# Latent attention with two sets of scores: by query for the row maximum, by key with the maximum as two rows of the product

## The chip, the core and the metric

The kernel runs on one core of a Trainium2 chip: a tensor engine (PE: matrix products into eight PSUM banks, with a queue of its own for loading the stationary operand), a vector engine (DVE), a scalar engine (ACT), GpSimd (POOL) and SyncE (SP), each with its own instruction queue in program order, tied together by semaphores; DMAs are issued from the queues of SP, POOL and ACT. The metric is the device time of one execution in microseconds, as a median of runs. A profiled execution gives each instruction's start and duration, and PEclk, the clock that PE was granted as a share of its full speed (1.00 is 2.4 GHz, 0.50 is 1.2 GHz).

## What is computed

The program is a chain of eight layers on 1024 tokens of 256 features, each followed by a residual and a layer norm. The change is in the fifth, a causal attention with a latent of 64 features, 16 heads of 16 features (8 without and 8 with a rotary turn), 2 sequences of 512 tokens:

```python
def _L2_attn_ref(x, W_kvD, W_qD, W_kU, W_vU, W_qU, W_rk, W_rq, W_o):
    ...
    kv_d = lin(x, W_kvD)
    q_d = lin(x, W_qD)
    k_c = lin(kv_d, W_kU)
    q_c = lin(q_d, W_qU)
    v = lin(kv_d, W_vU)
    k_r = rope_interleaved(lin(x, W_rk))
    q_r = rope_interleaved(lin(q_d, W_rq))
    ...
    scores = jnp.einsum('bqhd,bkhd->bhqk', q, k) * scale
    causal = jnp.tril(jnp.ones((T, T), dtype=bool))
    scores = jnp.where(causal[None, None], scores, -jnp.inf)
    probs = jax.nn.softmax(scores, axis=-1)
    attn = jnp.einsum('bhqk,bkhd->bqhd', probs, v).reshape(B, T, C)
    return lin(attn, W_o)
```

## The kernel before

All of it is in `latent_attention`. PE first makes the latent (L1859), the rotary parts (L1867, L1877), the parts without rotation (L1875) and V (L1884), in two halves of the tokens (one sequence each). ACT and DVE split keys and queries into a high and a low part of fewer bits (`parts`), so that products in the fast type add up to full precision. DMAs then carry the 16 feature rows of a pair of heads from `parts` to `k_feat` (SP, L1832) and, for each of its heads alone, to `q_own` (POOL, L1839; one set by ACT), where the rows of the other head are zero. Four blocks of 32 rows (high and low of both, in all four combinations) make up the 128 contraction rows of one product, which gives the scores.

A unit is one head of one sequence; four units are a pair of heads, and there are 32 units. `scores` (L1889) makes, for each of four query tiles, one product of 128 queries by 128 to 512 keys into banks 0 to 3 (L1910) and adds the causal mask to its last 128 columns by a product with the identity (L1912). `maxima` (DVE, L2059) takes the negative row maximum, `exps` (ACT, L2003) the exponentials with that as bias, into `probs`. `causal_transposes` (PE, L1387) turns the ten 128 by 128 blocks into banks 4, 5 and 7, from where ACT (L2013, L2015) and DVE (L2082) copy them to `probs_t`. After four units `attend` (L1926) multiplies them with V and, in the same product, with ones, so that bank 6 holds context and row sums; DVE takes the reciprocals of the bank in four pieces, spread over three units (`invert`, L2067), and multiplies (`context`, L2073). The two sequences' products of `attend` sit in two halves of the array's columns.

PE's order by hand is: scores of unit n + 1, then (each fourth time) `attend` of the pair before, then the transposes of unit n. `attend` waits until `context` of the pair before it has read bank 6 (`ctx_read`). SP also issues the loads for the next layer (`nxt.load`, L510 to L519) after the staging of pairs 0 and 1; POOL does four pieces of the next layer's scaling (`nxt.scale_up`, L527, L529) between its DMAs.

## Time and profile before

| | us |
|---|---|
| median of 3 runs | 1629.24 |
| lowest, highest | 1626.26, 1629.35 |
| span of the profiled execution | 1624.8 |

The profiled execution is one more run of the same program; its span goes from its first to its last instruction, and the runs' times also hold what lies around that, here 4.4 us between the span and the median. Over the whole span the page gives PE 1501.2 us busy (92%), DVE 1059.6 (65%), ACT 870.4 (54%) and POOL 507.7 (31%). A busy time counts an instruction from its start to its end; on PE these overlap, so that how long a step takes is read from the starts of two following steps, not from durations. A name and a time in square brackets at the end of a row tell how long the engine had been idle before it and who let it go.

### The profile page before, as it was taken

How to read it: one execution, taken by the hardware profiler on the slowest of the kernel's cores; microseconds unless marked ns; L12 is line 12 of the kernel's file. 1: busy time of each engine (PE TensorE's matmuls, PEld its weight loads, DVE VectorE, ACT ScalarE, POOL GpSimd, SP SyncE). 2: the span in 40 equal slices, each digit the busy share in tenths (PEclk: the TensorE clock that was granted, in tenths of full speed). 3: DMA queues.
4: the chain of work that ended last, by engine and by line, in shares of the span. 5: the costliest groups of instructions: out<-in, count | busy, mean ns of one | idle time of the engine just before them, and what ended most of it. 6: DMA issues, size and time to landing. Idle time of an engine off the chain costs nothing. (4 is left out here: it accounts for less than half of the span.)

```text
span 1624.8 us, 27445 instructions
## 1 busy us (share of the span) xinstructions
PE 1501.2 (92%) x9589; PEld 1244.6 (77%) x9589; DVE 1059.6 (65%) x2023; ACT 870.4 (54%) x1959; POOL 507.7 (31%) x570
## 2 busy tenths in 40 slices
PE   9799989999999999998788879899999999996987
PEld 7578878788889788887456648678888888875966
DVE  3675456566565554445567764578888888887975
ACT  4433346565565433334466635466666666665734
POOL 0145435254253064453756244011111111101300
PEclk9799999999999999999899979999999999998999
DMA  4321110000001363320465330100000000001000
GB/s 155 105 71 52 52 53 21 20 0 19 0 0 41 113 156 104 93 75 1 89 87 63 37 72 1 56 20 21 10 10 19 19 10 10 19 1 54 2 1 27
DMA packets 70178, 71.51 MB, mean 44 GB/s; under 512 B 26104, under 2 KB 59224, under 8 KB 70096
## 3 DMA queue, kind: packets, MB, share of 16 engines
q1 hardware_dynamic: 64672, 64.73, 14.6%
q0 software_dynamic: 4448, 4.14, 2.3%
q10 hardware_dynamic: 976, 1.57, 0.3%
q8 instruction: 48, 0.79, 0.2%
q14 instruction: 34, 0.28, 0.1%
HBM read 59.77 MB, written 1.21 MB: 38 GB/s over the span
## 5 line engine op out<-in xcount | busy, mean ns | idle before, releaser
L2471 ACT ACTIVATE diff_att_probs<-psum,diff_att_neg_max 128x512 f32<-128x512 f32 x256 | 174.7, 697 | 28.2 <-DVE diff_att_neg_max L2535 28.2
L2535 DVE TENSOR_REDUCE diff_att_neg_max<-psum 128x2 f32<-128x1024 f32 x128 | 153.2, 1218 | 26.4 <-PE psum L2361 26.4
L1447 POOL TENSOR_TENSOR gqa_att_probs<-gqa_att_probs,gqa_att_inv_sum 128x128 f32<-128x128 f32 (+3 forms) x128 | 88.3, 722 | 158.0 <-DVE gqa_att_inv_sum L1581 158.0
L2382 PE MATMUL psum<-x_feat,diff_att_mixed_t 128*128 128x128 f32 x1024 | 125.3, 276 | 0.9 <-ACT diff_att_mixed_t L2477 0.8
L2382 PEld LDWEIGHTS psum<-x_feat,diff_att_mixed_t 128*128 128x128 f32 x1024 | 122.1, 193 | 4.6 <-issue 1.9
L553 POOL TENSOR_TENSOR ahead_w_hi<-ahead_w,ahead_zeros 128x512 fp32r<-128x512 f32 x16 | 16.7, 1041 | 277.4 <-DMA ahead_w<-in_L_attn_Wv 277.3
L1542 ACT ACTIVATE gqa_att_probs<-psum,gqa_att_neg_max 128x128 f32<-128x128 f32 (+3 forms) x128 | 66.5, 526 | 55.2 <-DVE gqa_att_neg_max L1575 55.2
L1068 POOL TENSOR_TENSOR top_scaled<-top_scaled,top_wb 128x512 f32<-128x512 f32 x48 | 65.3, 1366 | 84.6 <-DVE top_scaled L1044 78.6
L2547 DVE SCALAR_TENSOR_TENSOR diff_att_mixed<-diff_att_probs,diff_att_ratio 128x512 f32<-128x512 f32 x128 | 87.7, 748 | 1.1
L1044 DVE TENSOR_TENSOR top_scaled<-top_gate,psum 128x512 f32<-128x512 f32 x48 | 32.9, 687 | 77.5 <-PE psum L101 55.7
L1839 POOL DMA_DIRECT2D mla_att_q_own<-mla_att_parts x136 | 69.3, 518 | 44.8 <-PE psum L1912 44.2
L1018 ACT ACTIVATE top_gate<-psum 128x512 f32<-128x512 f32 x48 | 28.6, 597 | 101.0 <-PE psum L101 101.0
L2003 ACT ACTIVATE mla_att_probs<-psum,mla_att_neg_max 128x128 f32<-128x128 f32 (+3 forms) x128 | 65.1, 531 | 30.5 <-DVE mla_att_neg_max L2059 21.2
L2368 PE MATMUL psum<-ident,diff_att_mixed 128*128 128x128 f32 x512 | 70.7, 281 | 9.0 <-DVE diff_att_mixed L2547 6.8
L99 PE MATMUL psum<-x_hi,top_w_hi 128*128 128x512 f32 x192 | 76.6, 399 | 0.0
L100 PE MATMUL psum<-x_lo,top_w_hi 128*128 128x512 f32 x192 | 76.2, 397 | 0.0
L101 PE MATMUL psum<-x_hi,top_w_lo 128*128 128x512 f32 x192 | 76.1, 397 | 0.0
L2477 ACT ACTIVATE diff_att_mixed_t<-psum 128x512 f32<-128x512 f32 x128 | 71.1, 626 | 6.8 <-PE psum L2368 6.8
L2368 PEld LDWEIGHTS psum<-ident,diff_att_mixed 128*128 128x128 f32 x512 | 57.2, 142 | 18.0 <-DVE diff_att_mixed L2547 6.8
L1602 DVE TENSOR_TENSOR gqa_att_pt_lo<-psum,gqa_att_pt_hi 128x384 fp32r<-128x384 f32 (+1 forms) x96 | 54.5, 596 | 17.9 <-ACT gqa_att_pt_hi L1564 17.9
L1068 POOL TENSOR_TENSOR golden_scaled<-golden_scaled,golden_wb 128x512 f32<-128x512 f32 x32 | 49.3, 1554 | 50.2 <-DMA golden_wb<-golden_w_dram 27.8
L1910 PE MATMUL psum<-mla_att_k_feat,mla_att_q_own 128*128 128x128 f32 (+3 forms) x128 | 47.6, 428 | 17.7 <-ACT mla_att_probs L2003 12.5
(482 smaller groups left out, 4880.4 us busy)
## 6 DMA issues: line engine op xcount, KB each, us to landing
top_wb<-top_w_dram SPq DMA_DIRECT2D x16, 384.0 KB, 4.1
golden_wb<-golden_w_dram SPq DMA_DIRECT2D x8, 512.0 KB, 4.6
top_wb<-top_w_dram SPq DMA_DIRECT2D x16, 256.0 KB, 4.2
mla_att_q_own<-mla_att_parts POOLq DMA_DIRECT2D x104, 32.0 KB, 3.8
ahead_w_nat<-in_L_ffn_w SPq DMA_DIRECT2D x16, 192.0 KB, 3.1
ahead_w_nat<-in_L_ffn_v SPq DMA_DIRECT2D x16, 192.0 KB, 4.4
top_down_w<-in_L_ffn_w SPq DMA_DIRECT2D x1, 3072.0 KB, 12.4
mla_att_k_feat<-mla_att_parts SPq DMA_DIRECT2D x48, 64.0 KB, 5.5
```

The source lines that it names most:

```text
L99: nc.tensor.matmul(out, s_hi, m_hi, start=start, stop=False)
L100: nc.tensor.matmul(out, s_hi, m_lo, start=False, stop=False)
L101: return nc.tensor.matmul(out, s_lo, m_hi, start=False, stop=stop)
L1068: self.nc.gpsimd.tensor_tensor(self.scaled[:, q % self.scaled_slots, cols], self.scaled[:, q % self.scaled_slots, cols], self.wb[:, self.w ...
L1447: last = nc.gpsimd.tensor_tensor(tile, tile, inv_sum[:, s, qt:qt + 1].to_broadcast([P, (qt + 1) * P]), ALU.mult)
L1839: eng.dma_start(q_own[to:to + 8, p % 2, j, cols].bitcast(F32), parts[at_row:at_row + 8, 1, kind, Q_PARTS[part], cols].bitcast(F32)).then_i ...
L2368: last = nc.tensor.transpose(bank[4 + kt % 2][:, qt * P:(qt + 1) * P], mixed[:, u % 2, qt, kt * P:(kt + 1) * P], ident[:])
L2382: last = nc.tensor.matmul(bank[6][:, qt * P:(qt + 1) * P], mixed_t[:, u % 2, kt, qt * P:(qt + 1) * P], v_tok[:, head, b * QT + kt, :], sta ...
L2471: last = nc.scalar.activation(probs[:, qt, m, :], bank[2 * (qt % 2) + m], ACT.Exp, bias=neg_max[:, qt, m:m + 1], accum_out=row_sum[:, qt, ...
L2477: nc.scalar.activation(mixed_t[:, u % 2, kt, :], bank[4 + kt % 2], ACT.Copy).then_inc(t_read, 1)
L2535: nc.vector.tensor_reduce(neg_max[:, qt, :], psum[:, 2 * (qt % 2):2 * (qt % 2) + 2, :], AX.X, ALU.max, negate=True).then_inc(maxed, 1)
L2547: last = nc.vector.scalar_tensor_tensor(mixed[:, u % 2, qt, :], probs[:, qt, 1, :], ratio[:, qt:qt + 1], probs[:, qt, 0, :], ALU.mult, ALU ...
```

## The change

The scores are made twice. `max_fill` makes them as before with the queries on the output's partitions, two heads ahead of their use, in two banks (4 and 5) in turn, five fills of 512 columns per head for both sequences together; DVE takes the maxima from there (`maxima`), splits the sixteen columns of maxima of a head (two sequences, four tiles, high and low) in `split_shift`, PE turns them into sixteen rows (`turn_shift`, bank 7), ACT copies these to `shift_rows`, and an SP DMA lays them as two rows of 1024 into `q_own` (`stage_shift`). `score_fill` then makes the scores with the keys on the partitions, from 98 contraction rows: 96 of features and two of maxima against ones in `k_feat`; the result has the maximum already taken off, in banks 0 to 3 in turn. ACT's exponentials take no bias, are 512 columns wide and write `probs_t` directly. The transposes, their copies and `probs` are gone. The parts are three instead of four (low by low is left out), staged by one DMA for both kinds of features, in three slots instead of two; queries of the second head of a pair go by POOL, of the first by SP. `attend` is called per head, one head behind; the order of PE in a step of the main loop is five times a score fill and a maximum fill, then `attend` of the head before, then `turn_shift`. `invert` takes the whole bank in one instruction and stands with `context` between the maxima of odd heads. V's product for all tokens comes after both halves' projections, and `read_v` after both halves' parts. `nxt.load` goes from SP to POOL, and the four `scale_up` pieces to its last four pairs.

```diff
--- before
+++ after
@@ -1768,22 +1768,23 @@
...
+    K_PARTS, Q_PARTS = (HIGH, LOW, HIGH), (HIGH, HIGH, LOW)
+    STACK = TILE * len(K_PARTS)
+    SHIFTED = STACK + 2
+    SLOTS, AHEAD, RING, MAX_RING = 3, 2, 4, 2
...
+    MAX_FILLS = [[(0, 3, 0)], [(0, 2, 0), (0, 0, 3 * P)], [(1, 3, 0)], [(1, 2, 0), (1, 0, 3 * P)], [(0, 1, 0), (1, 1, 2 * P)]]
+    FILLS = [[(0, 0, 0)], [(0, 1, 0), (0, 3, 3 * P)], [(1, 0, 0)], [(1, 1, 0), (1, 3, 3 * P)], [(0, 2, 0), (1, 2, 2 * P)]]
+    NF = len(FILLS)
...
+            k_feat = at.sb("k_feat", [P, SLOTS, T], F32R)
+            q_own = at.sb("q_own", [P, SLOTS, PAIR, T], F32R)
...
+            probs_t = at.sb("probs_t", [P, 2, NF * HALF])
...
+            shift_parts = at.sb("shift_parts", [P, 2, 2 * BATCH * QT], F32R)
+            shift_rows = at.sb("shift_rows", [2 * BATCH * QT, 2, P], F32R)
...
+            def stage_k(eng, p, cols, made):
+                for part, kept in enumerate(K_PARTS):
+                    eng.dma_start(k_feat[part * TILE:(part + 1) * TILE, p % SLOTS, cols].bitcast(F32),
+                                  parts[p * HD:(p + 1) * HD, 0, :, kept, cols].bitcast(F32)).then_inc(made, 16)
...
+            def stage_q(eng, p, j, cols, made):
...
+                for part, kept in enumerate(Q_PARTS):
...
+                    eng.dma_start(q_own[to:to + HD, p % SLOTS, j, cols].bitcast(F32),
+                                  parts[own:own + HD // 2, 1, :, kept, cols].bitcast(F32)).then_inc(made, 16)
...
+                def stage_shift(n):
+                    sp.wait_ge(shift_copied, n + 1)
+                    sp.dma_start(q_own[STACK:SHIFTED, n // PAIR % SLOTS, n % PAIR, :].bitcast(F32),
+                                 shift_rows[:, n % 2, :].bitcast(F32)).then_inc(shift_staged[n % 2], 16)
...
-                nxt.load(sp)
...
+                stage_k(sp, 1, everything, staged[1])
+                stage_q(sp, 1, 0, everything, staged[1])
+                for n in range(AHEAD):
+                    stage_shift(n)
+                stage_k(sp, 2, everything, staged[2])
+                stage_q(sp, 2, 0, everything, staged[2])
+                for n in range(HEADS - AHEAD):
+                    stage_shift(n + AHEAD)
+                    p = n // PAIR + SLOTS
+                    if n % PAIR and p < PAIRS:
+                        wait_slot(sp, p)
+                        stage_k(sp, p, everything, staged[p % SLOTS])
+                        stage_q(sp, p, 0, everything, staged[p % SLOTS])
...
+                def max_fill(n, i):
...
+                    out = bank[RING + g % MAX_RING]
...
+                        pe.wait_ge(maxed, g - MAX_RING + 1)
...
+                        pe.wait_ge(v_read, NT)
...
+                    for b, qt, at_col in MAX_FILLS[i]:
+                        queries, keys = b * SEQ + qt * P, (qt + 1) * P
+                        nc.tensor.matmul(out[:, at_col:at_col + keys], q_own[0:STACK, p % SLOTS, j, queries:queries + P],
+                                         k_feat[0:STACK, p % SLOTS, b * SEQ:b * SEQ + keys], start=True, stop=False)
+                        last = nc.tensor.matmul(out[:, at_col + qt * P:at_col + keys], env.identb[:], env.causal[:], start=False, stop=True)
+                    last.then_inc(max_made, 1)
...
+                def turn_shift(n):
+                    pe.wait_ge(shift_split, n + 1)
...
+                    nc.tensor.transpose(bank[7][0:2 * BATCH * QT, 0:P], shift_parts[:, n % 2, :].bitcast(F32), env.ident[:]).then_inc(shift_turned, 1)
...
+                def score_fill(n, i):
...
+                    out = bank[g % RING]
...
+                        pe.wait_ge(exped, g - RING + 1)
...
+                    if i == 0:
+                        pe.wait_ge(shift_staged[n % 2], (n // 2 + 1) * 16)
+                    for b, kt, at_col in FILLS[i]:
+                        keys, queries = b * SEQ + kt * P, SEQ - kt * P
+                        nc.tensor.matmul(out[:, at_col:at_col + queries], k_feat[0:SHIFTED, p % SLOTS, keys:keys + P],
+                                         q_own[0:SHIFTED, p % SLOTS, j, keys:(b + 1) * SEQ], start=True, stop=False)
+                        last = nc.tensor.matmul(out[:, at_col:at_col + P], env.causal[:], env.identb[:], start=False, stop=True)
+                    last.then_inc(scores_made, 1)
...
+                def attend(n):
...
+                    pe.wait_ge(exped, (n + 1) * NF)
+                    if p and j == 0:
                         pe.wait_ge(ctx_read, p)
...
-                    causal_transposes(nc, env, lambda qt: probs[:, n % 2, qt, :], t_made)
-                attend(PAIRS - 1, UNITS)
+                    for kt in range(QT):
+                        for b in range(BATCH):
...
+                            mm = nc.tensor.matmul(bank[6][WIDE * b:WIDE * (b + 1), kt * P:SEQ], v_pad[:, b * QT + kt, n, :],
+                                                  probs_t[:, n % 2, chunk:chunk + SEQ - kt * P],
+                                                  start=j + kt == 0, stop=j + kt == PAIR - 1 + QT - 1)
+                    mm.then_inc(valued, 1)
...
+                for i in range(NF):
+                    max_fill(0, i)
+                for i in range(2):
+                    max_fill(1, i)
+                turn_shift(0)
+                for i in range(2, NF):
+                    max_fill(1, i)
+                turn_shift(1)
+                for n in range(HEADS):
+                    for i in range(NF):
+                        score_fill(n, i)
+                        if n + AHEAD < HEADS:
+                            max_fill(n + AHEAD, i)
+                    if n:
+                        attend(n - 1)
+                    if n + AHEAD < HEADS:
+                        turn_shift(n + AHEAD)
+                attend(HEADS - 1)
...
+                nc.gpsimd.memset(k_feat[STACK:SHIFTED].bitcast(F32), 1.0).then_inc(k_filled, 1)
...
-                        nxt.scale_up(pool, p - 2)
...
+                    stage_q(pool, 0, 1, half_cols(half), second_staged)
+                for p in range(1, SLOTS):
+                    stage_q(pool, p, 1, everything, pool_staged[p])
+                nxt.load(pool)
+                for p in range(SLOTS, PAIRS):
+                    wait_slot(pool, p)
+                    stage_q(pool, p, 1, everything, pool_staged[p % SLOTS])
+                    if p >= PAIRS - 4:
+                        nxt.scale_up(pool, p - (PAIRS - 4))
...
+                def copy_shift(n):
+                    act.wait_ge(shift_turned, n + 1)
...
+                    nc.scalar.activation(shift_rows[:, n % 2, :], bank[7][0:2 * BATCH * QT, 0:P], ACT.Copy).then_inc(shift_copied, 1)
...
+                for n in range(AHEAD):
+                    copy_shift(n)
+                for n in range(HEADS):
...
+                        act.wait_ge(valued, n - 1)
+                    for i in range(NF):
...
+                        act.wait_ge(scores_made, g + 1)
+                        nc.scalar.activation(probs_t[:, n % 2, i * HALF:(i + 1) * HALF], bank[g % RING], ACT.Exp).then_inc(exped, 1)
+                    if n + AHEAD < HEADS:
+                        copy_shift(n + AHEAD)
...
+                for slot in range(SLOTS):
+                    nc.vector.memset(q_own[:, slot].bitcast(F32), 0.0).then_inc(zeroed, 1)
...
-                def invert(p, chunks):
+                def maxima(n, i):
...
+                    source = bank[RING + g % MAX_RING]
+                    dve.wait_ge(max_made, g + 1)
...
+                        last = nc.vector.tensor_reduce(neg_max[:, s, b * QT + qt::QT][:, 0:count],
+                                                       source.rearrange("p (b k) -> p b k", b=count), AX.X, ALU.max, negate=True)
...
+                        for b, qt, at_col in MAX_FILLS[i]:
+                            last = nc.vector.tensor_reduce(neg_max[:, s, b * QT + qt:b * QT + qt + 1], source[:, at_col:at_col + (qt + 1) * P],
+                                                           AX.X, ALU.max, negate=True)
+                    last.then_inc(maxed, 1)
...
+                def split_shift(n):
...
+                    dve.wait_ge(maxed, (n + 1) * NF)
...
+                    nc.vector.tensor_copy(shift_parts[:, s, 0:count], neg_max[:, s]).then_inc(shift_rounded, 1)
+                    dve.wait_ge(shift_rounded, n + 1)
...
+                                            ALU.subtract).then_inc(shift_split, 1)
...
+                def invert(p):
+                    dve.wait_ge(valued, PAIR * p + PAIR)
...
-                    for i in chunks:
-                        nc.vector.reciprocal(inv[:, i * P:(i + 1) * P], bank[6][:, i * P:(i + 1) * P]).then_inc(inverted, 1)
...
+                    nc.vector.reciprocal(inv[:], bank[6]).then_inc(inverted, 1)
...
+                def context(p, b):
...
+                    if b == 0:
+                        dve.wait_ge(inverted, p + 1)
+                    return nc.vector.tensor_tensor(ctx[to:to + TILE, p // 4, b * SEQ:(b + 1) * SEQ], bank[6][b * WIDE:b * WIDE + TILE],
+                                                   inv[b * WIDE + TILE:(b + 1) * WIDE, :], ALU.mult)
...
+                for n in range(AHEAD):
+                    for i in range(NF):
+                        maxima(n, i)
+                    split_shift(n)
+                for n in range(HEADS):
+                    p = (n - PAIR - 1) // PAIR if n % PAIR and n > PAIR else None
+                    for i in range(NF):
+                        if n + AHEAD < HEADS:
+                            maxima(n + AHEAD, i)
+                        if p is not None and i == 1:
+                            invert(p)
+                        elif p is not None and i == 2:
+                            context(p, 0)
+                        elif p is not None and i == 3:
+                            context(p, 1).then_inc(ctx_read, 1)
+                    if n + AHEAD < HEADS:
+                        split_shift(n + AHEAD)
+                invert(PAIRS - 1)
+                context(PAIRS - 1, 0)
+                context(PAIRS - 1, 1).then_inc(ctx_read, 1)
...
```

## Rows read from the trace of the kernel before

**Rows 1.** Busy time by stretch: length, engines (instructions), PEclk, DMA share, GB/s.

```profile
770.40:791.00 20.60, 20.60 (x57) 10.60 (x57) 12.91 (x21) 8.22 (x19) 19.91 (x23) 1.00 0.18 36
791.00:822.10 31.10, 18.57 (x90) 14.21 (x88) 14.44 (x30) 15.70 (x39) 19.40 (x39) 0.73 0.80 140
...
839.10:856.10 17.00, 14.97 (x104) 10.58 (x105) 13.02 (x27) 11.77 (x24) 11.05 (x19) 1.00 0.51 62
```

**Rows 2.** PE's timeline over a pair: start us, us, engine, line.

```profile
839.11 4.53 PE L1926 MATMUL psum<-mla_att_probs_t,mla_att_v_pad 128*64 128x512 f32 x32 [0.68 <-DVE ahead_ctx L2073]
...
856.10 4.53 PE L1926 MATMUL psum<-mla_att_probs_t,mla_att_v_pad 128*64 128x512 f32 x32 [0.68 <-DVE ahead_ctx L2073]
...
860.56 1.31 PE L1387 MATMUL psum<-ident,mla_att_probs 128*128 128x128 f32 x10
...
861.62 0.31 PE L1910 MATMUL psum<-mla_att_k_feat,mla_att_q_own 128*128 128x128 f32 x1
...
862.36 0.47 PE L1910 MATMUL psum<-mla_att_k_feat,mla_att_q_own 128*128 128x512 f32 x1
862.68 0.23 PE L1912 MATMUL psum<-causal,identb 128*128 128x128 bf16 x1
862.74 1.26 PE L1387 MATMUL psum<-ident,mla_att_probs 128*128 128x128 f32 x10
```

**Rows 3.** Groups by line and shape, 822.1 to 941.6, DVE then ACT.

```profile
L2082 DVE COPY mla_att_probs_t<-psum 128x384 f32<-128x384 f32 x28 | 15.4, 552 | 30.1 <-PE psum L1387 30.1
...
L2059 DVE TENSOR_REDUCE mla_att_neg_max<-psum 128x1 f32<-128x512 f32 x27 | 18.4, 682 | 0.1
...
L2059 DVE TENSOR_REDUCE mla_att_neg_max<-psum 128x1 f32<-128x384 f32 x27 | 14.8, 548 | 0.1
...
L2059 DVE TENSOR_REDUCE mla_att_neg_max<-psum 128x1 f32<-128x128 f32 x26 | 6.3, 243 | 0.2
...
L2003 ACT ACTIVATE mla_att_probs<-psum,mla_att_neg_max 128x512 f32<-128x512 f32 x27 | 18.6, 687 | 0.7 <-DVE mla_att_neg_max L2059 0.2
```

**Rows 4.** DVE's timeline: four maxima in a row, and the stage's end.

```profile
855.99 1.69 DVE L2059 TENSOR_REDUCE mla_att_neg_max<-psum 128x1 f32<-128x128 f32 x4
...
947.95 3.39 DVE L2067 RECIPROCAL mla_att_inv<-psum 128x128 f32<-128x128 f32 x4 [6.45 <-PE psum L1926]
951.38 1.39 DVE L2073 TENSOR_TENSOR ahead_ctx<-psum,mla_att_inv 32x512 f32<-32x512 f32 x2
```

**Rows 5.** Busy time by stretch: the last pair's value products.

```profile
941.60:945.00 3.40, 3.35 (x10) 1.40 (x12) 0.00 (x0) 0.00 (x0) 0.00 (x0) 0.51 0.00 0
```

**Rows 6.** PE's timeline: V product, a unit at half clock, last value products.

```profile
780.78 1.89 PE L1884 MATMUL psum<-ahead_w_t,mla_att_latent 128*128 128x256 f32 x8
...
815.87 0.45 PE L1910 MATMUL psum<-mla_att_k_feat,mla_att_q_own 128*128 128x128 f32 x1 [3.38 <-issue]
...
817.92 2.34 PE L1387 MATMUL psum<-ident,mla_att_probs 128*128 128x128 f32 x10
...
941.65 6.20 PE L1926 MATMUL psum<-mla_att_probs_t,mla_att_v_pad 128*64 128x512 f32 x32 [1.83 <-DVE ahead_ctx L2073]
```

**Rows 7.** Timelines of DVE, ACT and SP in the projections and start-up.

```profile
771.08 1.76 DVE L2026 MEMSET mla_att_q_own<- 128x2048 f32 x1 [0.49 <-issue]
...
791.51 1.47 DVE L2053 TENSOR_TENSOR mla_att_parts<-mla_att_probs,mla_att_parts 128x512 fp32r<-128x512 f32 x2
...
792.16 1.44 ACT L1981 ACTIVATE mla_att_v_pad<-psum 128x128 f32<-128x128 f32 x8
...
780.27 24.63 SPq L1832 DMA_DIRECT2D mla_att_k_feat<-mla_att_parts  x32
```

**Rows 8.** DMA issues, 778 to 800 and 830 to 900: KB, us to landing.

```profile
mla_att_k_feat<-mla_att_parts SPq DMA_DIRECT2D x30, 32.0 KB, 2.3
...
mla_att_k_feat<-mla_att_parts SPq DMA_DIRECT2D x32, 64.0 KB, 5.3
```

250 lines of the change are left out of this document (82 added, 168 removed).

## The prediction

> **What bounds the kernel now.** I read four views in this order: busy time by stretch, to find the stage and its parts; the tensor engine's (PE's) timeline over one pair of heads; the vector engine's (DVE's) and scalar engine's (ACT's) groups by shape; and the DMA landings. The stage that changes begins at 770.4 us and falls into projections, in which PE is always busy, a start-up of 31.1 us in which PE is busy for 18.57 at a mean clock of 0.73, a steady part, and a tail [rows 1]. The reader should see in the steady part that no engine is full: of 17.0 us PE is busy 14.97, DVE 13.02, ACT 11.77. Its period is the distance of two value products of a pair, 839.11 to 856.10, so 17.0 us per pair and 8.5 per head [rows 2]. PE's share per pair is 4.46 (value products, 856.10 to 860.56), four score units of 1.12 (861.62 to 862.74) and four sets of transposes of 1.06 (860.56 to 861.62): 13.2 us [rows 2]. The other 3.8 are short hand-overs: score to maximum to exponential to transpose.
>
> **PE's work.** Per head (two old units) the transposes go, 2 x 1.06 = 2.12, and a second set of scores comes, 2 x 1.12 = 2.24 [rows 2]. The eight products and eight masks have the widths of the old ones; 96 or 98 contraction rows instead of 128 I cost at nothing, since no row shows a product with fewer rows; the bounds are -0.1 and +0.3 per head (a tenth of the added set, either way, and a little more for loads). A whole bank (512 columns) takes 0.38 (862.36 to 862.74), a bank of two pieces (2.24 - 2 x 0.38)/3 = 0.49 [rows 2]. So a step of the new loop is 4.48 of interleaved fills, 2.23 of value products and 0.11 for the one small transpose (1.06/10): 6.82, against 6.6 before. PE gains nothing.
>
> **ACT and DVE work.** ACT loses the copies and does five exponentials of 0.687 per head [rows 3] instead of eight of mixed widths: about 3.4 + a small copy, far from full. DVE loses the 0.552 copies; its maxima stay at about 0.68 a bank, 3.2 per head back to back (four in a row took 1.69 [rows 4]), and two tiny split operations come, together 0.4 (estimate; no row here has their shape, and between 0.2 and 0.8 all lies beside PE). The reciprocal over a bank, four pieces in 3.39 [rows 4], becomes one instruction; I keep 3.35. Two context products are 1.39 [rows 4].
>
> **Where the order decides.** In an odd step (heads 3, 5, ..., 13) DVE's queue is: maxima of fills 0 and 1, reciprocal, maximum 2, context, maximum 3, context, maximum 4. PE's fifth maximum fill needs maximum 2 (two banks in turn), and the value products behind it wait for both contexts. From the step's start: fill 0 of the maxima ends at 0.38 + 0.32 + 0.23 = 0.93 (0.32 to its mask's start, 862.36 to 862.68, and 0.23 for the mask [rows 2]), maximum 0 ends at 1.64; fill 1 ends at 1.93, its two maxima (0.548 and 0.243, 0.08 of it overlapped [rows 3]) at 2.66; reciprocal to 5.93; maximum 2 to 6.50; context to 7.1; maximum 3 to 7.75; context to 8.45. PE meanwhile has finished its other fills at 3.98, idles to 6.6, does the fifth fill to 7.1, idles to 8.5, then value products 2.23 and the transpose: the odd step is 10.85 us. An even step has no reciprocal: 6.82. Together **17.7 us per pair, against 17.0**: the wait on transposes is gone, and a wait on the reciprocal, once split in three and laid into gaps, takes its place.
>
> **The clock.** PE's granted clock falls where PE idles: it is 1.00 in the steady part and 0.73 on the mean of the start-up [rows 1]. The closest place is the last pair of value products: they waited 1.83 for the context, the clock was 0.51 from 941.6 to 945, and they took 6.20 instead of 4.53, a loss of 1.67 [rows 2, 5, 6]. The odd step has the same form, with more idling (2.6 and 1.4 around one fill). A score unit at half clock (1.2 GHz) takes 2.05 (815.87 to 817.92) instead of 1.12 [rows 2, 6], so a drop that outlasts the value products by two units costs up to 1.1 + 1.9 = 3.0; one that doesn't come costs 0. I take 2.0 per odd step, nearest to the 1.67, with some of the next fills. The Trainium skill (TensorE: Matmul & The Clock Gate, section "Why this matters for your kernels") warns of idle gaps longer than either of these two; by it the clock would hold, which is the first rival below. The 1.83 us row speaks against it.
>
> **Start-up.** The first half's V product (1.89 with its drain, 1.7 without) moves behind the second half of the projections, so the parts, last written at 791.51 + 1.47 = 792.98, are there at 791.3 [rows 6, 7]. V's copies, 1.44 for half of them from 792.16, come together from 790.4; with a hand-over to PE between the halves they end at 793.9, which frees the first maximum bank [rows 7]. SP queues 12 DMAs for pair 0, six of them after the second half's parts (790.6); at 24.63/32 = 0.77 each the last is issued at 795.2 and lands 2.3 later, 797.5 [rows 7, 8]. Head 0's remaining fills, at half clock, maxima, split, transpose and ACT's copy take some 5: the first shift DMA is issued at 802.5. It stands behind pair 1's six DMAs on SP's queue, beside POOL's staging and the next layer's loads, which the change moves from SP to POOL and ahead; I give it the 5.3 of a loaded queue, between 2.3 and twice 5.3 [rows 8]. First score fill: 807.8 (803 to 812). DVE clears three slots of q_own instead of one, 1.76 each [rows 7]: the two more lie beside the projections, where DVE is busy 12.91 of 20.60 and its first product waits for PE [rows 1]; uncovered they would cost 3.5. POOL's clear of two rows of k_feat is needed only by the first score fill. POOL's queue: staging of pairs 1 and 2, then the loads, then pair 3, needed two steps later; SP's queue: a shift row waits behind six staging DMAs only every other head, with at least one step to spare.
>
> **The sum.** Step 0, largely at half clock and without value products, 8.2 (4.48 full, 4 x 2.05 half, taken 6.8, and 1.4 for the last maximum and split): 816.0. Steps 1 and 2: 6.82 each: 829.7. Six odd steps of 10.85 and five even of 6.82: 928.9. Clock 6 x 2.0: 940.9. Heads 14 and 15 have no maximum fills: score fills 2.24 and value products of head 13 2.23, reciprocal and contexts 4.85 with hand-overs, the last two value products 4.46, reciprocal and contexts again 4.85: 18.6, and 1.7 for the clock as in the last pair of before: **961.2**. The stage ends at 951.38 + 1.39 = 952.77 now [rows 4], so +8.4 us. The profiled span is 1624.8, the median 1629.24; the 4.4 between lie around the program and stay. 1629.24 + 8.4 = **1637.6**. What follows the stage is unchanged.
>
> **The rivals.** (1) *The clock holds in the steady part.* For it: steady steps of before ran at 1.00 with PE busy 14.97 of 17.0, and PE would be busy 13.6 of 17.7 [rows 1]. Against: the 1.83 us row [rows 6]. The Trainium skill's page speaks for it, as told under the clock. It takes away 12.0 + 1.7: +8.4 - 13.7 = -5.3, 1624.0, faster. It decides at 5.3/7 = 0.76 us of loss per idle place: below that the change gains. (2) *The shift rows come late at each head.* The row must be split, transposed, copied, sent by DMA and landed within one step. For: landings of 5.3 with a loaded queue [rows 8]; against: six or more us of slack and two heads of lead. If even heads waited 3 us, 7 x 3 = 21: 1658. (3) *The start-up is what was dear:* it took 31.1 us before [rows 1], and with nine staging DMAs per pair instead of 24 (both kinds in one) the first score fill comes at 803 at full clock, about 6 less: 1631.5, hardly distinguishable. That the change doesn't do what it says isn't open: the transposes and copies are gone from the text.
>
> **How the numbers follow.** Forecast 0.50 (1631 to 1647); rival 1 0.27 (1617 to 1630); rival 2 0.06; rival 3 0.17 (1627 to 1636). A measurement of this kernel tells 0.2% (3.3 us) from nothing. Faster: most of rival 1, a little of rival 3, 0.27. Same: the rest of these and the forecast's lower edge, 0.19. Slower: 0.54. The range reaches from the middle of rival 1 to the forecast's upper bounds (start-up +4, clock +6): 1619 to 1650; the likeliest case alone is 1631 to 1647.
>
> **What would show it.** Right: an odd step near 11 to 13 us and an even one near 7 to 9; PE idle before the value products of even heads, released by DVE's context; the fifth maximum fill released by a maximum after the reciprocal; granted clock below 1.00 between 830 and 930; first score fill between 803 and 812. Wrong: a clock of 1.00 throughout the steady part; score fills waiting for a DMA; a pair well below 17 us, which would mean that the fills are cheaper than the old units or that the reciprocal doesn't hold PE up.

## The result and the profile after

| | before | after |
|---|---|---|
| time, median of 4 | 1628.72 us (1626.26 to 1629.35) | 1655.03 us (1653.52 to 1657.33) |
| ratio | | 1.0158, 95% interval 1.0142 to 1.0174 |
| forecast | | 1637.6, range 1619 to 1650 |
| span of the profiled execution | 1624.8 | 1655.6 |
| stage, first projection to last context product | 770.40 to 952.77: 182.4 | 774.76 to 982.51: 207.75 |

The change is slower by 26.3 us on the medians, and the time lies above the forecast's range. The stage grew by 25.4 us. The profiled execution of after is its longest of four (1657.33) and reached the stage 4.4 us later than that of before; the code up to there is the same, and the profiles below reach it between 768.8 and 774.3, so that part isn't the change's. Below, times are counted from the stage's start where the kernels are compared.

Busy time by stretch, kernel after: from the stage's start to the first score fill, steps 0, 1, 2, 3 and 4 (a step is a head), and the tail.

```profile
core 0: us, PE busy (x) PEld busy (x) DVE busy (x) ACT busy (x) POOL busy (x), PEclk, DMA share, GB/s
774.76:817.59 42.83, 30.17 (x90) 16.34 (x91) 25.97 (x43) 10.96 (x30) 24.68 (x28) 0.81 0.56 104
817.59:827.12 9.53, 8.34 (x33) 5.74 (x33) 3.92 (x9) 2.98 (x5) 0.00 (x0) 0.50 0.40 67
827.12:839.65 12.53, 12.53 (x49) 7.47 (x50) 3.92 (x9) 3.25 (x6) 1.67 (x3) 0.51 0.22 16
839.65:846.51 6.86, 6.86 (x51) 4.39 (x49) 3.89 (x9) 3.26 (x6) 0.00 (x0) 1.00 0.60 65
846.51:859.75 13.24, 9.78 (x52) 5.63 (x51) 8.31 (x12) 3.25 (x6) 4.39 (x5) 0.74 0.33 29
859.75:866.61 6.86, 6.86 (x52) 4.39 (x51) 3.89 (x9) 3.25 (x6) 0.00 (x0) 1.00 0.58 65
961.49:982.51 21.02, 13.58 (x83) 7.95 (x81) 9.46 (x6) 5.38 (x11) 0.00 (x0) 0.90 0.00 1
```

Steps 2 and 4 are PE alone: busy 6.86 of 6.86 at clock 1.00. The later even steps are like them but begin a little before the clock is back (6.97 to 7.15). An odd step takes 13.24 with PE busy for 9.78. The pair is 20.1 us (20.4 later on) against 17.0 [rows 1]. Steps 0 and 1 run at half clock, and in step 1 PE is busy for all 12.53 us of it.

The odd step, PE and then DVE (start us, us; in brackets the idle time before and its releaser):

```profile
853.10 0.58 PE L1928 MATMUL psum<-mla_att_k_feat,mla_att_q_own 96*128 96x256 f32 x1 [2.45 <-DVE mla_att_neg_max L2108]
...
855.28 4.54 PE L1970 MATMUL psum<-mla_att_probs_t,mla_att_v_pad 128*64 128x512 f32 x16 [1.01 <-DVE ahead_ctx L2136]
```

```profile
849.15 3.35 DVE L2130 RECIPROCAL mla_att_inv<-psum 128x512 f32<-128x512 f32 x1
852.42 0.63 DVE L2108 TENSOR_REDUCE mla_att_neg_max<-psum 128x1 f32<-128x512 f32 x1
853.07 0.68 DVE L2136 TENSOR_TENSOR ahead_ctx<-psum,mla_att_inv 32x512 f32<-32x512 f32 x1
853.68 0.73 DVE L2112 TENSOR_REDUCE mla_att_neg_max<-psum 128x1 f32<-128x384 f32 x2
854.45 0.69 DVE L2136 TENSOR_TENSOR ahead_ctx<-psum,mla_att_inv 32x512 f32<-32x512 f32 x1
```

DVE works without a gap from the reciprocal to the second context. PE waits 2.45 for the maximum behind the reciprocal and 1.01 for the second context (1.3 to 1.6 in later odd steps). Then the value products take 4.54, against 2.37 in an even step: half clock.

The start-up: the maximum fill that waits for the rows of q, ACT's copy of head 0's shift rows, the issue of their transfer on SP's queue, and the first score fill.

```profile
802.04 0.76 PE L1928 MATMUL psum<-mla_att_k_feat,mla_att_q_own 96*128 96x512 f32 x1 [2.50 <-DMA mla_att_q_own<-mla_att_parts]
...
807.10 0.27 ACT L2051 ACTIVATE mla_att_shift_rows<-psum 16x128 fp32r<-16x128 f32 x1 [8.67 <-PE psum L1939]
...
807.39 4.92 SPq L1850 DMA_DIRECT2D mla_att_q_own<-mla_att_shift_rows  x2
...
817.59 0.76 PE L1956 MATMUL psum<-mla_att_q_own,mla_att_k_feat 98*128 98x512 f32 x1 [6.25 <-DMA mla_att_q_own<-mla_att_shift_rows]
```

The transfer of 8 KB is issued at 807.39 and the fill that needs it starts at 817.59, 10.2 us later. The loads for the next stage, which the change moved to POOL's queue, are issued from 801.15 to 807.16 and land 10.5 to 15.8 us after issue, so they are under way in those microseconds. The quickest and the slowest of them (KB, us to landing):

```profile
x_raw<-in_L_ffn_w_up_q POOLq DMA_DIRECT2D x1, 1024.0 KB, 10.5
...
ahead_wo_t<-in_L_attn_W_o POOLq DMA_DIRECT2D x1, 256.0 KB, 15.8
```

### The profile page after: what moved, and what is told of

It reads as the page before. It is cut to its first block and busy times, and to the rows that moved or that the text cites. A ratio compares the mean times of both kernels' runs of the same rounds, so it can differ in the third digit from the quotient of the medians.

```text
span 1655.6 us, 27013 instructions
## 1 busy us (share of the span) xinstructions
PE 1519.9 (92%) x9541; PEld 1243.3 (75%) x9541; DVE 1053.8 (64%) x1985; ACT 828.0 (50%) x1863; POOL 460.0 (28%) x473
## 5 line engine op out<-in xcount | busy, mean ns | idle before, releaser
L2108 DVE TENSOR_REDUCE mla_att_neg_max<-psum 128x1 f32<-128x512 f32 (+1 forms) x48 | 32.8, 684 | 61.0 <-PE psum L1930 60.8
L1928 PE MATMUL psum<-mla_att_k_feat,mla_att_q_own 96*128 96x512 f32 (+3 forms) x128 | 51.7, 450 | 18.2 <-DVE mla_att_neg_max L2108 14.7
L2429 PE MATMUL psum<-diff_att_k_hi,diff_att_q_hi 64*128 64x512 f32 x256 | 59.6, 461 | 5.2 <-DVE diff_att_q_lo L2598 4.6
L1970 PE MATMUL psum<-mla_att_probs_t,mla_att_v_pad 128*64 128x512 f32 (+3 forms) x256 | 54.3, 585 | 10.9 <-DVE ahead_ctx L2136 10.9
## 6 DMA issues: line engine op xcount, KB each, us to landing
top_down_w<-in_L_ffn_w SPq DMA_DIRECT2D x1, 3072.0 KB, 12.3
```

## The experiments

Two questions: what makes the odd step 13.2 us, and where the 12.5 us that the start-up and steps 0 to 2 took beyond the forecast come from. A single time spreads too much for a few microseconds (the kernel before took 1623.6 to 1633.7 in eight runs), so the stage's length in the profile is shown beside it: from its first projection to the next stage's first product, 183.3 before and 208.7 after. Where a time is given with an interval, several runs stand behind it.

| run | stage us | time us | odd steps us | steps 0, 1 us |
|---|---|---|---|---|
| after | 208.7 | 1655.03 | 13.2 to 13.4 | 9.5, 12.5 |
| two banks and pieces | 168.4 | 1613.51 | 7.1 | 9.5, 12.1 |
| banks alone | 192.3 | 1636.02 | 12.15 and 11.15 | 9.5, 11.5 |
| pieces in the odd step | 207.3 | 1656.95 | 12.9 | 9.5, 12.8 |
| gaps filled | 193.1 | 1639.74 | 11.1 to 11.2 | 9.5, 12.5 |
| loads later | 205.7 | 1650.49 | 17.2 once, 13.1 to 13.3 | 9.5, 12.4 |
| start filled | 205.5 | 1653.84 | 13.2 to 13.4 | 7.6, 12.4 |
| 128 rows | 201.9 | 1650.48 | 13.2 to 13.4 | 7.8, 6.9 |
| 128 rows again | 205.5 | 1651.80 | 13.2 to 13.4 | 9.5, 9.6 |
| step 0 filled | 205.7 | 1652.11 | 13.1 to 13.4 | 11.9, 6.9 |
| four parts | 157.9 | 1602.95 | 7.1 | 9.5, 8.6 |
| four parts, start filled | 161.1 | 1602.14 | 7.1 | 9.5, 12.6 |
| the same with 96 and 98 rows | 162.0 | 1609.12 | 7.1 | 9.5, 12.0 |
| banks alone with 128 rows | 194.5 | 1643.33 | 11.0 to 12.2 | 9.5, 12.3 |

### The odd step: banks, pieces, both

Both together: the pairs' sums lie in two banks by turns, and the reciprocal is cut into four pieces over the odd and the even step.

```diff
-    SLOTS, AHEAD, RING, MAX_RING = 3, 2, 4, 2
+    SLOTS, AHEAD, RING, MAX_RING = 3, 2, 3, 2
+    CTX = (6, 3)
...
-                    if p and j == 0:
-                        pe.wait_ge(ctx_read, p)
+                    if p >= 2 and j == 0:
+                        pe.wait_ge(ctx_read, p - 1)
...
-                    nc.vector.reciprocal(inv[:], bank[6]).then_inc(inverted, 1)
+                    for i in chunks:
+                        nc.vector.reciprocal(inv[:, i * P:(i + 1) * P], bank[CTX[p % 2]][:, i * P:(i + 1) * P]).then_inc(inverted, 1)
...
+                            invert(p, (0,) if odd else (3,))
...
+                    if p is not None and odd:
+                        invert(p, (1, 2))
```

> The change with the context sums of the pairs in two banks by turns (the ring of scores goes from 4 banks to 3), so that the value products no longer wait for the contexts of the pair before, and with the reciprocal cut in four pieces that are spread over the odd and the even step between VectorE's maxima. Nothing is left out. The changed kernel's odd step takes 13.3 us: TensorE waits 2.45 us behind the 3.35 us reciprocal and 1.0 to 1.6 us behind the contexts, and its value products then run at half clock. Theory 1 (those two waits and the clock that they cost are all that parts the odd step from the even one): a pair takes 13.7 to 14.5 us instead of 20.2, the granted clock is 1.00 in the steady pairs, and the time falls by 6 times 5.7 to 6.5 us, to 1613 to 1622. Theory 2 (VectorE's sum of work is the bound, wherever it lies: 10.8 us in an odd step and 5.6 in an even one, 16.4 a pair): a pair takes 16.4 to 17 us with TensorE waiting for the maxima, time 1631 to 1637. Theory 3 (three score banks are too few for ScalarE): waits for the exponentials appear and a pair takes over 17 us.

Measured: 1613.51 us (1610.89 to 1615.72, 5 runs), ratio to before 0.9916 (0.9888 to 0.9943). Busy time by stretch, steps 3 and 4, and a piece of the reciprocal in DVE's timeline:

```profile
841.25:848.37 7.12, 7.07 (x51) 4.47 (x50) 5.64 (x12) 3.25 (x6) 2.55 (x4) 1.00 0.44 41
848.37:855.50 7.13, 7.08 (x52) 4.47 (x51) 6.31 (x13) 3.25 (x6) 1.85 (x2) 1.00 0.73 76
```

```profile
843.88 0.95 DVE L2132 RECIPROCAL mla_att_inv<-psum 128x128 f32<-128x128 f32 x1
```

A pair takes 14.25 us and PE is busy for 14.15 of it. Theory 1 holds, and with it the change's idea: freed of the two waits, scores made twice beat the kernel before. DVE's 11.95 of work in a pair (5.64 + 6.31) isn't the bound when it is spread, so theory 2 falls (its 16.4 was too high from the start: the change's own steps 3 and 4 show 8.31 + 3.89 = 12.20); three score banks are enough, so theory 3 falls.

Which part did it? The banks alone are the first part of the diff above, with the reciprocal whole in its old place. The pieces alone keep one bank and lie between the maxima of the odd step:

```diff
-                        if p is not None and i == 1:
-                            invert(p)
-                        elif p is not None and i == 2:
-                            context(p, 0)
-                        elif p is not None and i == 3:
-                            context(p, 1).then_inc(ctx_read, 1)
+                        if p is not None and i < QT:
+                            invert(p, i)
+                        if p is not None and i == 3:
+                            context(p, 0)
+                            context(p, 1).then_inc(ctx_read, 1)
```

> The change with the two context banks by turns alone (three score banks); the reciprocal stays whole, in its place between the first and second maximum group of the odd step. Nothing is left out. Theory 1 (the two waits add up, and the reciprocal keeps its own): the 2.45 us wait behind the reciprocal stays, the 1.0 to 1.6 us wait for the contexts goes; an odd step is 6.9 + 2.45 = 9.3 us if the clock holds through one gap, 11.7 if the gap alone costs the 2.4 us that the clock took; a pair 16.2 to 18.6, time 1630 to 1646. Theory 2 (the whole gain of the run with both parts is that of the banks, the cutting is idle): pair 14.2 us, time 1614 to 1618.

> The change with the reciprocal cut in four pieces laid between the maxima of the odd step, one context bank as before, so both contexts come behind the last piece. Nothing is left out. Theory 1 (VectorE's chain in the odd step is as long as before, and the value products wait for its end): waits of TensorE for the maxima get smaller and more in number, the wait for the contexts grows to 3 to 4.5 us, and the odd step stays at 12.5 to 14 us; time 1650 to 1660. Theory 2 (the long reciprocal as one instruction is the harm): the odd step falls to 9 to 10 us, time 1628 to 1635.

Banks alone, steps 3, 4, 5 by stretch; pieces alone, PE's two waits in step 3:

```profile
840.04:852.19 12.15, 9.70 (x51) 5.43 (x49) 8.31 (x12) 3.25 (x6) 4.40 (x5) 0.72 0.36 31
852.19:859.07 6.88, 6.88 (x52) 4.41 (x50) 3.89 (x9) 3.25 (x6) 0.00 (x0) 0.99 0.58 65
859.07:870.22 11.15, 8.70 (x52) 5.00 (x51) 8.41 (x12) 3.25 (x6) 4.48 (x5) 0.85 0.40 33
```

```profile
850.81 0.38 PE L1928 MATMUL psum<-mla_att_k_feat,mla_att_q_own 96*128 96x256 f32 x1 [0.21 <-DVE mla_att_neg_max L2108]
...
854.64 4.54 PE L1970 MATMUL psum<-mla_att_probs_t,mla_att_v_pad 128*64 128x512 f32 x16 [3.13 <-DVE ahead_ctx L2136]
```

Banks alone take away the wait for the contexts; the 2.45 behind the reciprocal stays (12.15 - 9.70), and that one gap still halves the clock: the step would be 9.3 (6.86 + 2.45) if the clock held, and is 11.15 or 12.15. Pieces alone gain nothing: the 2.45 becomes 0.21, the wait for the contexts 3.13 instead of 1.01, and the odd step keeps 12.9. Theory 1 holds in both runs. Neither part makes an odd step of 7 us; the two were only tried together with pieces moved into the even step, so how much of the last 4 us is the moving isn't parted.

### What the clock costs in the odd step

Products without use keep PE busy in the two gaps; DVE and ACT do what they did.

```diff
+                        held = n % PAIR and n > PAIR and n + AHEAD < HEADS and i == NF - 1
+                        if held:
+                            pe.wait_ge(exped, n * NF + NF - RING + 1)
+                            keep_busy(nc, env, bank[(n * NF + NF) % RING], 9)
                         if n + AHEAD < HEADS:
                             max_fill(n + AHEAD, i)
+                        if held:
+                            keep_busy(nc, env, bank[(n * NF + NF) % RING], 5)
```

> The change with idle-filling products on TensorE in the two gaps of each odd step from step 3 on (9 ahead of the held maximum fill, 5 ahead of the value products, into a score bank that is overwritten afterwards). VectorE's and ScalarE's work is unchanged and nothing is left out. Theory 1 (2.4 of the 6.4 us that an odd step takes over an even one is the clock, lost because TensorE idles twice within 4 us): the clock stays at 1.00, the value products take 2.4 us, and the odd step 10.8 to 11.3 instead of 13.3; time 1638 to 1645. Theory 2 (the clock falls for another reason, such as the fills' 96 and 98 rows): the odd step stays at 13 us or more; time 1652 to 1660.

Steps 3 and 4 by stretch:

```profile
845.25:856.32 11.07, 10.16 (x65) 5.80 (x63) 8.31 (x12) 3.25 (x6) 4.39 (x5) 1.00 0.39 34
856.32:863.19 6.87, 6.87 (x52) 4.40 (x51) 3.89 (x9) 3.25 (x6) 0.00 (x0) 1.00 0.59 65
```

The clock stays at 1.00, the value products take 2.37, the odd step 11.07 to 11.19, and the stage gets 15.6 us shorter. So of the 6.4 us that an odd step takes over an even one, 2.2 are the clock and 4.2 PE's waits on DVE's chain. Theory 1 holds. Filling recovers the clock alone, and leaves the kernel slower than before.

### The late shift rows

```diff
-                nxt.load(pool)
                 for p in range(SLOTS, PAIRS):
                     wait_slot(pool, p)
                     stage_q(pool, p, 1, everything, pool_staged[p % SLOTS])
+                    if p == SLOTS:
+                        nxt.load(pool)
```

> The change with one thing moved: the load of the next stage on POOL's queue is issued behind the staging of pair 3 instead of ahead of it. Nothing is left out. In the changed kernel the first score fill waited 6.25 us for the shift rows' transfer, which was issued at 807.4 us and landed at 817.5, while these loads held the DMA engines (share 0.97). Theory 1 (the transfer is late because it lies behind the loads): it lands in 3 to 5 us, and the first score fill comes 5 to 7 us sooner after the stage's start (36 to 38 instead of 42.8 us), with as much off the time, 1647 to 1651 us. Theory 2 (the transfer is slow for itself): it takes about 10 us as before and the fill stays at 42 to 43 us, time 1652 to 1657.

The issue of the transfer on SP's queue, then PE's first score fill and that of step 3 (the stage starts at 771.13).

```profile
804.03 4.92 SPq L1850 DMA_DIRECT2D mla_att_q_own<-mla_att_shift_rows  x2
...
807.81 0.77 PE L1956 MATMUL psum<-mla_att_q_own,mla_att_k_feat 98*128 98x512 f32 x1
...
839.80 0.77 PE L1956 MATMUL psum<-mla_att_q_own,mla_att_k_feat 98*128 98x512 f32 x1 [2.94 <-DMA mla_att_q_own<-mla_att_shift_rows]
```

The first fill comes 36.7 us after the stage's start instead of 42.8 and no longer waits: theory 1. But the loads meet another shift row where they now run, that of head 3 (a wait of 2.94), and step 3 takes 17.2: of 6.1 us gained 3.0 stay in the stage. With the loads at the head of POOL's queue (in the run with four parts below) the first fill stands at 37.0 and no later fill waits.

### Half clock through steps 0 and 1

Three guesses: PE idled too long before; fills of 96 and 98 rows don't raise the clock and fills of 128 do; or no fill does, whatever its rows. First the two single edits, filling ahead of step 0 (10 and 22 products), and zero rows up to 128 (shown for the score fill; the maximum fill is edited in the same way, and POOL clears the added rows of `k_feat`):

```diff
+                    if i == 1:
+                        pe.wait_ge(nope_low, 4)
+                        keep_busy(nc, env, bank[0], 10)
...
+                keep_busy(nc, env, bank[0], 22)
                 for n in range(HEADS):
```

> The change with idle-filling products added on TensorE in the start-up: 10 behind the second maximum fill of head 0 and 22 ahead of step 0, into a bank that is overwritten later. Nothing is left out. Theory 1 (steps 0 and 1 run at half clock because TensorE idled in the start-up): with the gap filled the first score fills run at full clock, steps 0 and 1 take 7 to 8 us each instead of 9.6 and 12.4, time 1648 to 1652. Theory 2 (the fills of the steps themselves can't hold the clock): it falls back to 0.50 within steps 0 and 1, which keep 9 to 12 us; time 1652 to 1658.

```diff
-                        nc.tensor.matmul(out[:, at_col:at_col + queries], k_feat[0:SHIFTED, p % SLOTS, keys:keys + P],
-                                         q_own[0:SHIFTED, p % SLOTS, j, keys:(b + 1) * SEQ], start=True, stop=False)
+                        nc.tensor.matmul(out[:, at_col:at_col + queries], k_feat[:, p % SLOTS, keys:keys + P],
+                                         q_own[:, p % SLOTS, j, keys:(b + 1) * SEQ], start=True, stop=False)
```

> The change with 128 contraction rows in each maximum and score fill instead of 96 and 98; the rows added hold zeros on the side of the keys, so the sums are the same. Nothing is left out. Steps 0 and 1 of the changed kernel ran at a granted clock of 0.50 to 0.52 though TensorE was busy. Theory 1 (TensorE had idled too long before them, and rows don't matter): the two steps take 9.6 and 12.4 us as before, the odd steps later 13.2 to 13.4, time 1652 to 1657. Theory 2 (fills that use fewer rows of the array don't raise the clock): steps 0 and 1 come to 7 to 8 us each, and the odd steps, whose value products ran at half clock, to 11 to 11.5; time 1636 to 1643.

Start filled: the first score fill, and by stretch from there on:

```profile
815.10 0.47 PE L1956 MATMUL psum<-mla_att_q_own,mla_att_k_feat 98*128 98x512 f32 x1 [1.14 <-DMA mla_att_q_own<-mla_att_shift_rows]
...
815.10:817.70 2.60, 2.60 (x17) 1.77 (x17) 1.36 (x3) 1.51 (x3) 0.00 (x0) 0.95 1.06 195
817.70:822.65 4.95, 3.76 (x17) 2.79 (x17) 2.56 (x7) 1.48 (x3) 0.00 (x0) 0.50 0.43 71
822.65:834.20 11.55, 11.55 (x43) 6.99 (x45) 3.93 (x9) 3.26 (x6) 1.66 (x3) 0.50 0.19 15
```

The clock is up when step 0 begins and falls within 2.6 us, though PE is busy in them; it then stays at 0.50 through a step 1 in which PE is busy for 11.55 of 11.55 us. So the long idling of the start-up isn't the whole cause. The filling still left a gap of 1.14 just ahead of step 0, and whether the fall is that gap's or the fills' isn't parted; a gap of 1.19 between steps 0 and 1 left the clock at 1.00 in two other runs (128 rows here, step 0 filled below). Theory 1 missed step 1 (12.4), theory 2 step 0 (7.6).

128 rows, by stretch: step 0 in two parts, cut where the clock rises, then step 1.

```profile
816.19:820.67 4.48, 4.48 (x17) 2.85 (x17) 1.45 (x3) 1.59 (x3) 0.00 (x0) 0.50 0.78 124
820.67:824.01 3.34, 2.15 (x19) 1.67 (x18) 2.48 (x6) 1.39 (x3) 0.00 (x0) 1.00 0.00 0
824.01:830.91 6.90, 6.90 (x49) 4.43 (x50) 3.89 (x9) 3.26 (x6) 1.67 (x3) 1.00 0.13 13
```

The clock rose in step 0, at 820.7, 7.9 us ahead of the first value products; the later odd steps kept their 13.2 to 13.4, so half of theory 2 missed. The rise looked like an answer and didn't repeat:

> The change with 128 contraction rows in each fill once more, for its time in several executions. Nothing is left out. In its first profile the clock rose in step 0 and step 1 took 6.9 us; in two other kernels with 128 rows it rose only with the value products. Theory 1 (128 rows bring the clock back earlier, always): step 1 6.9 us again, median 1647 to 1651 us. Theory 2 (the rows don't decide it): step 1 of 8 to 12.4 us in this profile, and a median of 1651 to 1656, not to be told from the change's 1655.0.

Here the clock rose at 831.4, 1.3 us ahead of the value products, and step 1 took 9.6; 1651.80 us (1647.90 to 1655.50, 4 runs), 1.0128 of before (1.0097 to 1.0159), against 1.0158 (1.0142 to 1.0174) for the change, as theory 2 had it. Two more kernels with 128 rows (below) saw no rise before the value products, one more did. The guess that remained, denser work among the fills:

```diff
                         score_fill(n, i)
+                        if n == 0:
+                            keep_busy(nc, env, bank[6], 4)
```

> The change with four idle-filling products of 128 rows and 512 columns behind each of the five score fills of step 0, into the context bank, which is overwritten later. Nothing is left out. In ten of twelve profiled kernels the clock stayed at 0.50 through all fills of steps 0 and 1 and rose 1.4 to 4.5 us after the first value products began. Theory 1 (fills alone, however busy TensorE is, mostly don't raise the clock, and denser work does, value products or filling): the clock rises within step 0, 3 to 6 us after the first score fill; step 0 then takes 11 to 13 us with the filling in it and step 1 6.9 instead of 12.4. Theory 2 (it is time since the start-up's gaps that counts, or the value products for themselves): the clock stays at 0.50 through step 0, which takes 17 to 19 us, and step 1 keeps 8 to 12.4.

Step 0 by stretch, cut where the clock rises, and step 1:

```profile
815.63:820.00 4.37, 4.15 (x13) 2.24 (x15) 0.69 (x1) 0.86 (x2) 0.00 (x0) 0.50 0.72 133
820.00:827.55 7.55, 6.36 (x41) 3.73 (x39) 3.24 (x8) 2.12 (x4) 0.00 (x0) 0.99 0.00 0
827.55:834.46 6.91, 6.91 (x49) 4.45 (x49) 3.90 (x9) 3.25 (x6) 1.68 (x3) 1.00 0.13 15
```

The clock rises 4.4 us after the first score fill, and step 1 takes 6.91. In all eight other profiles with 96 and 98 rows it rose 1.8 to 4.7 us after the first value products began (read from stretches of 1 us), never before. With 128 rows it rose before them in three of five (7.9, 2.5 and 1.3 us), after them in two. So fills alone mostly don't bring a fallen clock back; other products among them did, the value products in ten profiles and the filling in its one; and more rows may help. Which property of the filling did it (its rows, its type, its length) isn't parted, and what the chip counts isn't settled by these runs.

### The parts that help, together

Two banks, pieces over both steps, 128 rows (the edits above), and the loads at the head of POOL's queue:

```diff
             def _(pool):
+                nxt.load(pool)
                 nc.gpsimd.memset(v_pad[:], 0.0).then_inc(v_filled, 1)
...
-                nxt.load(pool)
                 for p in range(SLOTS, PAIRS):
```

> The change with four parts: two context banks by turns, the reciprocal in four pieces over odd and even step, 128 contraction rows in the fills (zeros beyond the 96 and 98), and the load of the next stage's data at the head of POOL's queue instead of behind the staging of pair 2. Nothing is left out. Expected if the parts add: pairs of 14.2 us at full clock as in the run with the first two parts; steps 0 and 1 in 7.8 and 6.9 us instead of 9.5 and 12.1; the first score fill 36 to 38 us after the stage's start instead of 43.9 and no later wait for shift rows. Stage of 155 to 158 us instead of 168.4, time 1600 to 1605. If the early loads hold up the staging of pairs 0 to 2 instead, the first score fill stays at 42 to 45 us and the time at 1606 to 1610.

By stretch: to the first score fill, steps 0, 1, 3; then the maximum fill that waits for the rows of q.

```profile
772.55:809.58 37.03, 29.89 (x91) 16.32 (x91) 25.98 (x43) 10.69 (x29) 27.23 (x29) 0.86 0.66 121
809.58:819.11 9.53, 8.34 (x33) 5.74 (x33) 3.92 (x9) 3.25 (x6) 0.00 (x0) 0.50 0.56 59
819.11:827.74 8.63, 8.63 (x50) 5.50 (x51) 3.92 (x9) 3.25 (x6) 1.61 (x3) 0.78 0.16 16
...
834.58:841.69 7.11, 7.04 (x51) 4.45 (x49) 5.64 (x12) 3.26 (x6) 2.55 (x4) 1.00 0.43 40
...
800.57 0.76 PE L1930 MATMUL psum<-mla_att_k_feat,mla_att_q_own 128*128 128x512 f32 x1 [3.25 <-DMA mla_att_q_own<-mla_att_parts]
```

1602.95 us (1601.53 to 1604.95, 4 runs), 0.9843 of before (0.9824 to 0.9862): faster than both kernels. Against the run with two banks and pieces the stage is 10.5 us shorter: 6.9 by the sooner first fill (43.9 to 37.0) and 3.5 by steps 0 and 1. Those two missed the 7.8 and 6.9 that were expected, and since the moment of the clock's rise differs between profiles, the 3.5 aren't shown to be the rows'. The early loads cost little at the start: the wait of a maximum fill for the rows of q grows from 2.50 to 3.25. Three runs beside it, on the rows and the filling once more (the filling is the first of the two edits shown for the start):

> The kernel with two context banks by turns, the reciprocal in pieces, 128 contraction rows and the early load, and with 10 idle-filling products on TensorE behind the second maximum fill of head 0, where it waits for the rows of q in the start-up. Nothing is left out. Without the filling its steps 0 and 1 took 9.5 and 8.6 us, at a granted clock of 0.50 until well into step 1. Theory 1 (a clock that is up stays up through fills of 128 rows): steps 0 and 1 take 7.5 to 7.8 and 6.9 us, the stage 154 to 155.5 instead of 157.9 us, time 1599 to 1602. Theory 2 (the wait for the shift rows between the maxima and step 0 takes the clock down anyway): steps 0 and 1 keep 17 to 18 us together, time 1602 to 1605.

> The same kernel with the fills' 96 and 98 rows as in the change, not 128. Nothing is left out. Theory 1 (fills of fewer rows, without value products between them, don't hold a clock that is up): the clock is up through the maxima of the start-up and falls within step 0 or 1 though TensorE works on; the two steps take 19 to 21.5 us together, time 1605 to 1609. Theory 2 (rows don't matter, the filling does): 14.4 to 14.7 us together, as with 128 rows, time 1599 to 1602.

> The change with two context banks by turns and the reciprocal whole in its place, and with 128 contraction rows in the fills. Nothing is left out. With 96 and 98 rows the odd steps took 12.15 and 11.15 us by turns, at a granted clock of 0.72 and 0.85, behind one wait of 2.45 us. Theory 1 (the gap alone takes the clock down, whatever the rows): odd steps of 11 to 12.2 us again. Theory 2 (the gap does it only together with the fills' few rows): odd steps of 9.3 to 9.6 us at a clock of 1.00, and with steps 0 and 1 quicker by 5 to 7 us a time of 1616 to 1620; without that 1628 to 1633.

With filling in the start-up and 128 rows: 1602.14 us (1597.97 to 1609.96), 0.9829 (0.9798 to 0.9860), not to be told from the run without filling. In its profile, the longest of four, the clock fell during the maxima at 804.4 and steps 0 and 1 took 9.5 and 12.6, more than either theory had: both missed. The same without 128 rows: 9.5 and 12.0, 1609.12. The sum is at the upper end of theory 1's, but here too the clock fell during the maxima (804.2, behind a wait of 2.25 that the filling didn't cover) and not in the steps, so neither run shows what rows do to a clock that is up. Banks alone with 128 rows: odd steps of 11.0 to 12.2, as with fewer rows; the gap takes the clock down whatever the rows, theory 1. Its one time, 1643.33, is above every time that was expected, and above banks alone (1636.02).

## Why the prediction was wrong

The direction and the mechanism of the odd step were right; four terms were too small. Counted from the stage's start, the forecast gave 190.8 us for the stage and 207.75 were measured, 17.0 more:

- **First score fill**: forecast 37.4, measured 42.8, +5.4. The shift rows' issue was right (32.1 forecast, 807.39 - 774.76 = 32.6 measured), and so was the step before it: the rows of q, forecast at 27.1, let their fill go at 27.3. The landing was mis-sized: 5.3 taken from the staging rows [rows 8], 10.2 measured, almost the upper bound of twice 5.3. The loads that the prediction itself had named as ahead of it are the cause; moving them brought the fill to 36.7.
- **Steps 0 to 2**: forecast 21.8 (8.2 + 6.82 + 6.82), measured 28.9, +7.1, the largest term. The step that failed is "Steps 1 and 2: 6.82 each": I let the clock return within step 0 and stay, and no bound covered its staying away through step 1 (12.5). The prediction's own figures would have priced that: four units at half clock, 8.2, with the 1.4 behind them make 9.6 for step 0 (9.53 measured), and with value products of twice 2.23 they make 12.7 for step 1 (12.53 measured). Rows of before showed half clock in the start-up [rows 6], none showed what brings it back. The run with step 0 filled shows, in its one profile, that other products among the fills can; the cause behind that stays open.
- **Steps 3 to 13**: forecast 111.2, measured 115.0, +3.8. The order of DVE's queue gave both waits: 2.6 and 1.4 forecast, 2.45 and 1.0 to 1.6 measured, and the second context ended 8.6 us into step 3 (8.45 forecast). Without the clock's fall an odd step is 11.1 (forecast 10.85); the clock is 2.2 where 2.0 was taken. Six times 0.4 to 0.5 and five even steps 0.2 longer on the mean make the rest.
- **Tail**: forecast 20.3, measured 21.0, +0.7. PE's step of 6.82 was right (6.86), and so were the fills with 96 and 98 rows costed at nothing: with 128 rows the same even step takes 6.84.

The remark that 4.4 us lie around the program was wrong too: it set the span of one execution against the median of others. Where span and time of the same execution are on record they differ by 1.9 to 2.0 in the kernel before (29 executions) and by 1.7 to 1.8 in the kernel after. The sum didn't suffer, since it adds a difference of stages to the median.

**The rivals.** (1) That the clock holds is false as the kernel stands; where it was made to hold, by filling, the kernel still took 1639.7, because filling doesn't shorten steps 0 and 1 or the landing. Its own working, 12.0 for six odd steps, was near: 6 x 2.2 = 13.2. The Trainium skill (TensorE: Matmul & The Clock Gate, section "Why this matters for your kernels") warns of idle gaps longer than the two of the odd step; the trace doesn't follow it as a line below which nothing happens, since in the run with banks alone a single gap of 2.45 us halved the clock in each of six odd steps. The 1.83 us row [rows 6] was the better guide. (2) Late shift rows at each head: 1658 was close to the time for the wrong reason, since only the first fill waited. (3) A start-up 6 us shorter went the other way, and didn't come true with the loads out of the way either: the first fill then stood at 36.7 and 37.0, near the forecast's 37.4 and not at this rival's 32.6 (803 - 770.4).

## What to carry to other kernels

A long instruction on a helper engine, put between short ones that the bound engine waits for, costs twice: the wait, and the clock of what follows. Take away both what it holds up (a second bank for its input) and its length in one place (pieces over all the steps). A second bank alone, and pieces within the odd step alone, left that step at 11 us or more. When a change moves loads to another queue, look for the small transfer on the critical path that will now share the DMA engines with them, and price it by a loaded landing of the same moment. And give a half clock at a loop's entry a bound of its own: every step until other work than the loop's first products is seen.

## What the runs showed of the hardware beyond what was expected

- Half clock under full load: PE busy for 12.53 of 12.53 us in step 1 at 0.51. In the run with the start filled the clock fell from 1.00 to 0.50 within the first score fills, PE busy for 2.60 of the 2.60 us, though behind a gap of 1.14.
- One idle gap of 2.45 us was enough to halve the clock for the products behind it: value products 4.54 instead of 2.37 in three odd steps, 3.7 to 4.1 in the other three (banks alone).
- A reciprocal of 128 x 512 takes 3.35 us, five times a maximum over the same columns (0.63 to 0.69); of 128 x 128 it takes 0.95.
- An 8 KB transfer took 10.2 us from issue to use beside the next stage's loads, and at most 3.8 (804.03 to 807.81) without them.
